# Mixture of experts: transposed features kept as two overlapping 128-row windows, gate started one expert earlier

### What is the reference?

```python
h = h + _L0_ffn_ref(_layernorm(h, axis=-1), ...)

def _L0_ffn_ref(x, w1, b1, w2, b2, down_w, down_b, up_w, gamma, beta):   # H=192, D=256, E=8, TOP_K=2
    logits = _gelu(x @ w1 + b1) @ w2 + b2
    routing = jax.nn.softmax(logits, axis=-1)
    topv, topi = jax.lax.top_k(routing, TOP_K)
    sparse = jnp.sum(jax.nn.one_hot(topi, E) * topv[..., None], axis=-2)
    sparse = sparse / (jnp.sum(sparse, axis=-1, keepdims=True) + EPS)
    z = _gelu(jnp.einsum('bsh,ehd->bsed', x, down_w) + down_b)
    expert_out = jnp.einsum('bsed,edh->bseh', z, up_w)
    moe_out = jnp.einsum('bseh,bse->bsh', expert_out, sparse)
    return _layer_norm(x + moe_out, gamma, beta)
```

### What does the change do?

Before, the 192 features were three pairs of 64-row thirds, (0,1), (2,0), (1,2): three transposes per group of 112 rows, three PSUM copies, and a normalised tile 256 wide so that a pair could be read across its end. Now there are two overlapping windows, rows 0 to 127 and 64 to 191: two transposes, two copies, and a normalised tile 192 wide. The low rest of the last third is one more DVE instruction, and POOL's part has 64 rows in place of 128. On ACT the copies of x's high bits (`high_x`) come after expert 1 in place of expert 2; the first gate product on PE and its gelu on ACT come at expert 3 in place of 4, the second at 4 in place of 5, and the four gate parts on DVE at 4 to 7 in place of 5 to 7 and the end. The exponential on ACT stays at 5, and POOL's `low_x` at 2. The number of matmuls that multiply is unchanged.

```diff
@@ -1066,9 +1066,9 @@
     def ps(name):
         return ctx.enter_context(nc.psum_tensor(name, [128, BANK], F32))
 
-    raw = sb("m_raw", [128, NE * 3 * DH])
-    raw_w1 = sb("m_raw_w1", [128, 3, RH])
-    w_top = [sb(f"m_w_top{a}", [128, 3 * DH]) for a in range(2)]
+    raw = sb("m_raw", [128, NE * 2 * DH])
+    raw_w1 = sb("m_raw_w1", [128, 2, RH])
+    w_top = [sb(f"m_w_top{a}", [128, 2 * DH]) for a in range(2)]
     w1_st = sb("m_w1_st", [128, NL, RH], F32R)
     down_st = sb("m_down_st", [128, NE, NL, DH], F32R)
     up_high = sb("m_up_high", [128, NE, M2, E], F32R)
@@ -1083,9 +1083,9 @@
     lower = sb("m_lower", [TP, NE, NE])
     h_in = [sb(f"m_h{p}", [TP, T, E]) for p in range(2)]
     h_beta = [sb(f"m_hb{p}", [TP, T, E]) for p in range(2)]
-    xn = [sb(f"m_x{p}", [TP, T, E + THIRD]) for p in range(2)]
-    xT = sb("m_xT", [128, 3, N])
-    x_top = sb("m_x_top", [128, 3, N])
+    xn = [sb(f"m_x{p}", [TP, T, E]) for p in range(2)]
+    xT = sb("m_xT", [128, 2, N])
+    x_top = sb("m_x_top", [128, 2, N])
     x_st = [sb(f"m_x_st{p}", [128, 3, N], F32R) for p in range(2)]
     uT = sb("m_uT", [RH, N])
     bst = sb("m_bst", [TP, T, 6])
@@ -1191,9 +1191,9 @@
             eng.wait_ge(semaphore, value)
 
     N_WEIGHTS = 7
-    RAW_PARTS = [4, 4, 2]
-
-    raw_down = raw[:].rearrange("p (n j o) -> p n j o", n=NE, j=3)
+    RAW_PARTS = [2, 2, 2]
+
+    raw_down = raw[:].rearrange("p (n j o) -> p n j o", n=NE, j=2)
     raw_up = raw[:, 0:NE * M2 * E].rearrange("p (n m o) -> p n m o", n=NE, m=M2)
     UP = NE + 1
 
@@ -1207,8 +1207,8 @@
             return which, raw_w, top, [(up_high[:, i - UP], top)], [(up_low[:, i - UP], raw_w, top)]
         raw_w, stack = (raw_down[:, i - 1], down_st[:, i - 1]) if which else (raw_w1[:], w1_st[:])
         size = stack.shape[2]
-        top = w_top[i % 2][:, 0:3 * size].rearrange("p (a o) -> p a o", a=3)
-        high, low = stack_parts(raw_w, top, stack)
+        top = w_top[i % 2][:, 0:2 * size].rearrange("p (a o) -> p a o", a=2)
+        high, low = stack_windows(raw_w, top, stack)
         return which, raw_w, top, high, low
 
     def three_passes(pe, o, left, right, chunks):
@@ -1232,9 +1232,8 @@
                 dma(h_in[p][:], rows, h_loaded[p])
 
             load((0, 0, 0))
-            for j, pair in enumerate(PAIRS):
-                for o, i in thirds(pair):
-                    dma(raw_w1[o, j, :], w1[i], raw_in[0])
+            for j, start in enumerate(WINDOWS):
+                dma(raw_w1[:, j, :], w1[start:start + 128], raw_in[0])
             dma(b1_sb[:], b1.rearrange("(p a) -> p a", a=1), weights_in)
             dma(w2_sb[:], w2, weights_in)
             for m in range(M2):
@@ -1243,9 +1242,8 @@
             for row, tile, size in ((gamma, gamma_bc, E), (beta, beta_bc, E), (b2, b2_bc, NE)):
                 shape = [TP, tile.shape[1], size]
                 dma(tile[:], row.rearrange("(a b o) -> a b o", a=1, b=1).to_broadcast(shape), weights_in)
-            for j, pair in enumerate(PAIRS):
-                for o, i in thirds(pair):
-                    dma(raw_down[o, :, j, :], down_w[:, i, :].rearrange("n p o -> p n o"), raw_in[1])
+            for j, start in enumerate(WINDOWS):
+                dma(raw_down[:, :, j, :], down_w[:, start:start + 128, :].rearrange("n p o -> p n o"), raw_in[1])
             load((1, 0, 1))
             sp.wait_ge(w_low, UP)
             for m in range(M2):
@@ -1312,7 +1310,8 @@
             def low_x(tile):
                 n, k, p = tile
                 pool.wait_ge(x_top_ready, n + 1)
-                nc.gpsimd.tensor_tensor(x_st[p][:, 2, :], xT[:, 2, :], x_top[:, 2, :], ALU.subtract
+                rows = slice(0, THIRD)
+                nc.gpsimd.tensor_tensor(x_st[p][rows, 1, :], xT[rows, 0, :], x_top[rows, 0, :], ALU.subtract
                                         ).then_inc(x_low_ready, 1)
 
             def low_z(e, st):
@@ -1345,17 +1344,17 @@
             def front(u, st):
 
                 n, k, p = st.front
-                bank = fb[(p + u) % 2]
-
-                wait(pe, front_free, 5 * n + u - (1 if u in (1, 2) else 0))
-                if u < 3:
+                bank = fb[u % 2]
+
+                wait(pe, front_free, 4 * n + (0, 0, 2, 3)[u])
+                if u < 2:
                     if u == 0:
                         pe.wait_ge(xn_ready, T * (n + 1))
-                    start = STARTS[u]
+                    start = WINDOWS[u]
                     for t in range(T):
                         last = pe.transpose(bank[0:128, t * TP:(t + 1) * TP], xn[p][:, t, start:start + 128],
                                             ident[0:TP, 0:TP])
-                elif u == 3:
+                elif u == 2:
                     pe.wait_ge(x_high_ready, n + 1)
                     pe.wait_ge(x_low_third, n + 1)
                     pe.wait_ge(x_low_ready, n + 1)
@@ -1372,7 +1371,7 @@
 
             def stacked(o, left, right):
 
-                for i, j in enumerate(RIGHT):
+                for i, j in enumerate(MOVING):
                     last = pe.matmul(o, left[:, i, :], right[:, j, :], start=(i == 0), stop=(i == NL - 1))
                 return last
 
@@ -1411,7 +1410,7 @@
                     if st.experts is not None:
                         down(e, st)
                     if st.front is not None:
-                        for u in ((0, 1), (2,), (), (), (3,), (4,), (), ())[e]:
+                        for u in ((0, 1), (), (), (2,), (3,), (), (), ())[e]:
                             front(u, st)
                     if e == 0 and st.end is not None:
                         up(NE - 1, st.end)
@@ -1425,18 +1424,18 @@
         def _(act):
             def front(u, st):
                 n, k, p = st.front
-                if u == 4:
+                if u == 3:
                     act.wait_ge(gate_step, GATE_OPS * n + 3)
                     nc.scalar.activation(ex[:], shifted[:], ACT.Exp).then_inc(ex_ready, 1)
                     return
-                act.wait_ge(front_ready, 5 * n + u + 1)
-                if u < 3:
+                act.wait_ge(front_ready, 4 * n + u + 1)
+                if u < 2:
                     if u == 0:
                         wait(act, x_low_third, n)
                         wait(act, x_low_ready, n)
-                    ins = nc.scalar.copy(xT[:, u, :], fb[(p + u) % 2][:, 0:N])
+                    ins = nc.scalar.copy(xT[:, u, :], fb[u % 2][:, 0:N])
                 else:
-                    ins = nc.scalar.activation(uT[:], fb[(p + u) % 2][0:RH, 0:N], ACT.Gelu, bias=b1_sb[:, 0:1])
+                    ins = nc.scalar.activation(uT[:], fb[u % 2][0:RH, 0:N], ACT.Gelu, bias=b1_sb[:, 0:1])
                 ins.then_inc(front_free, 1)
 
             def gelu(e, st):
@@ -1458,8 +1457,8 @@
             def high_x(tile):
                 n, k, p = tile
                 act.wait_ge(x_top_ready, n + 1)
-                for rows, j in ((slice(0, 128), 0), (slice(0, THIRD), 1)):
-                    last = nc.scalar.copy(x_st[p][rows, j, :], x_top[rows, j, :])
+                for rows, j, window in ((slice(0, 128), 0, 0), (slice(THIRD, 128), 2, 1)):
+                    last = nc.scalar.copy(x_st[p][rows, j, :], x_top[rows, window, :])
                 last.then_inc(x_high_ready, 1)
 
             def high_weights(first, end):
@@ -1472,13 +1471,13 @@
 
             def step(st):
                 if st.first:
-                    for u in range(3):
+                    for u in range(2):
                         front(u, st)
                     high_weights(0, 1)
                     high_x(st.front)
+                    front(2, st)
+                    high_weights(1, UP)
                     front(3, st)
-                    high_weights(1, UP)
-                    front(4, st)
                     high_weights(UP, UP + NE)
                     return
                 for e in range(NE):
@@ -1486,9 +1485,9 @@
                         gelu(e, st)
                         high_z(e, st)
                     if st.front is not None:
-                        for u in ((0, 1), (2,), (), (), (3,), (4,), (), ())[e]:
+                        for u in ((0, 1), (), (), (2,), (), (3,), (), ())[e]:
                             front(u, st)
-                    if st.front is not None and e == 2:
+                    if st.front is not None and e == 1:
                         high_x(st.front)
 
             act.wait_ge(weights_in, 16 * N_WEIGHTS)
@@ -1512,10 +1511,8 @@
                 dve.wait_ge(pool_own, 2 * n + 2)
                 wait(dve, acc_done, T * NE * (n - 2) + T)
                 for t in range(T):
-                    for o, size in ((E, THIRD), (0, E)):
-                        last = nc.vector.tensor_scalar(xn[p][:, t, o:o + size], h_in[p][:, t, 0:size],
-                                                       mv[:, t, 0:1], rstd[:, t, 1:2], ALU.subtract, ALU.mult)
-                    last.then_inc(xn_ready, 1)
```

(22 more changed lines are left out.)

### What does the profiler show before the change?

The page is one execution under the profiler, slowest core; times in us unless marked ns, Lnnn a source line. Parts: engine busy times, 40 slices in busy tenths (PEclk is TensorE's granted clock), DMA queues, the critical chain, the costliest instruction groups (busy, mean ns, idle before and its releaser), DMA issues. The chain is left out here.

```text
span 4160.5 us, 96149 instructions
## 1 busy us (share of the span) xinstructions
PE 3789.1 (91%) x29983; PEld 2904.9 (70%) x29983; DVE 2855.7 (69%) x6614; ACT 2020.3 (49%) x3838; POOL 1846.6 (44%) x2133
## 2 busy tenths in 40 slices
PE   5986899999999999999999977999999999999998
PEld 4986566555555555555555536888888888888887
DVE  2554566656566666666666637888888888888886
ACT  4653344444444444444444435555555555555554
POOL 0001454444454444444444423555555555555554
PEclk9998799989999999999999988999999999999999
DMA  6562554444444344533444421000000000000000
GB/s 142 139 168 42 63 70 57 65 63 58 56 64 67 56 56 60 68 58 56 64 66 57 61 42 44 21 13 20 13 20 13 20 13 20 13 20 13 20 13 15
DMA packets 273012, 206.89 MB, mean 50 GB/s; under 512 B 25424, under 2 KB 269200, under 8 KB 269200
## 3 DMA queue, kind: packets, MB, share of 16 engines
q1 hardware_dynamic: 268704, 193.08, 28.2%
q10 hardware_dynamic: 4080, 10.48, 0.8%
HBM read 85.65 MB, written 36.47 MB: 29 GB/s over the span
## 5 line engine op out<-in xcount | busy, mean ns | idle before, releaser
L1017 DVE TENSOR_REDUCE a_mx<-a_sm 128x2 f32<-128x546 f32 x768 | 555.6, 723 | 555.5 <-PE a_sm L785 539.8
L1323 POOL TENSOR_TENSOR m_zl<-m_z,m_z_top 128x448 fp32r<-128x448 f32 x312 | 464.7, 1490 | 668.5 <-DVE m_z_top L40 668.5
L1376 PE MATMUL m_hid<-m_x_st,m_down_st 128*128 128x448 f32 x3120 | 699.1, 370 | 0.4 <-issue 0.4
L854 ACT ACTIVATE a_p<-a_st 128x546 f32<-128x546 f32 x768 | 478.3, 623 | 429.7 <-PE a_st L782 277.6
L1376 PEld LDWEIGHTS m_hid<-m_x_st,m_down_st 128*128 128x128 f32 x3120 | 566.4, 190 | 41.1
L1456 ACT CAST m_zh<-m_z_top 128x896 fp32r<-128x896 f32 x312 | 294.6, 944 | 550.7 <-DVE m_z_top L40 550.7
L1218 PE MATMUL m_up_ps<-m_up_low,m_zh 128*112 128x192 f32 x2496 | 461.0, 266 | 78.0 <-POOL m_zl L1323 73.5
L1449 ACT ACTIVATE m_z<-m_hid,m_downb 128x448 f32<-128x448 f32 x624 | 384.4, 636 | 165.8 <-PE m_hid L1376 164.7
L1218 PE MATMUL m_up_ps<-m_up_high,m_zl 128*112 128x192 f32 x2496 | 449.3, 261 | 0.0
L1218 PE MATMUL m_up_ps<-m_up_high,m_zh 128*112 128x192 f32 x2496 | 449.1, 262 | 0.0
L1218 PEld LDWEIGHTS m_up_ps<-m_up_low,m_zh 128*112 128x112 f32 x2496 | 353.4, 178 | 115.5 <-DVE m_acc L1634 96.7
(11 more groups left out here) (170 smaller groups left out, 7170.5 us busy)
## 6 DMA issues: line engine op xcount, KB each, us to landing
a_qst<-a_parts SPq DMA_DIRECT2D x384, 102.4 KB, 4.2
a_kst<-a_parts SPq DMA_DIRECT2D x384, 102.4 KB, 5.0
t_pix<-x SPq DMA_DIRECT2D x24, 1568.0 KB
m_h<-mixed_scratch SPq DMA_DIRECT2D x39, 336.0 KB, 3.2
out<-m_y SPq DMA_DIRECT2D x39, 336.0 KB, 2.9
mixed_scratch<-a_ho SPq DMA_DIRECT2D x64, 192.0 KB
tokens_scratch<-t_tok ACTq DMA_DIRECT2D x8, 1176.0 KB
a_hf<-tokens_scratch SPq DMA_DIRECT2D x64, 96.0 KB
```

What stands on the lines that cost most here:

```text
L854: nc.scalar.activation(prob[h // HG][:, h % HG], st[:, :, 0:NT], ACT.Exp).then_inc(exp_done, 1)
L1017: nc.vector.tensor_reduce(mx[:, :, h], sm[:, :, 0:NT], AX.X, ALU.max).then_inc(max_done, 1)
L1323: nc.gpsimd.tensor_tensor(z_low[e % 2][:, 1, :], z[e % 2][:, 1, :], z_top[e % 2][:, 1, :], ALU.subtract).then_inc(z_low_rest, 1)
L1376: last = pe.matmul(o, left[:, i, :], right[:, j, :], start=(i == 0), stop=(i == NL - 1))
```

### What were the times without the change?

| What | Value |
|---|---|
| time, median of 3 | 4162.53 us |
| the profiled execution: time, span | 4162.26 us, 4160.5 us |
| granted TensorE clock, 2600 to 4100 us | 1.00 of full speed |
| busy in 3200 to 3400 us: PE, DVE, ACT, POOL | 188.8, 173.4, 109.9, 109.7 us |
| period of a tile on PE (a `down(6)` at 3183.88 us, the next tile's at 3225.25 us) | 41.37 us |
| mean of one: ACT `m_xT` copy, ACT `m_x_st` copy | 529, 561 ns |
| mean of one: DVE `m_x` of 192 columns, DVE `m_x_top` of 1344 columns | 571, 850 ns |
| mean of one: POOL `m_zl`, ACT table load | 1490, 1283 ns |

### Did it help?

The edit cost 1.4% of the run time.

The changed kernel takes 4215.27 us (median of 6 runs, 4212.39 to 4234.32), the kernel before 4161.19 us in the same comparison: a ratio of 1.014 (95% interval 1.0117 to 1.0162). It was forecast 0.4% faster and is 1.4% slower. The profiled execution took 4214.99 us, with a span of 4213.2 us.

What follows compares the result with a forecast made beforehand. PE was taken as busy for all but about 2.4 us of each 41.4 us expert tile; terms of -0.55, -0.3, -2.2, +1.5 and +1.1 gave about -0.4 us, times 39, and 2 us less at the start: 4145 us, 8 in 10 between 4118 and 4174.

Steps and rivals of the forecast that it cites:

- The wait was forecast: PE, first gate product right behind down(3): waits for low_x about 1.5 us in every tile, a new wait.
- The transposes, with the waits around them: PE: a third of the transposes leaves, about 0.53 us a tile, and some 0.3 us of wait for the third copy.
- the way to a slower time: Wait for low_x adds fully, chain behind normalisation keeps its length: about +0.5 us a tile, 4182 us; slower 0.21.
- the term for the waits behind it: PE before up(5) and up(6): old waits of 2.2 us a tile go, 1.1 us of new ones come.
- the old waits of 2.2 us: PE idle in the tile read: 0.74 us before up(5), 1.42 before up(6), both ended by POOL's m_zl.
- the first gate part: DVE: about 0.7 us of work that now comes between normalisation and z_top(5).
- The wait before up(6): PE: up(6) expected still to wait about 1 us, as the low_x wait eats nearly all of the DVE gain.
- The gain on DVE: DVE: the 64-column normalisations go, 115.1 us, 3.0 us a tile, so z_top(5) and the chain to up(6) can start earlier.

### Why was the prediction wrong?

**The main cause.** The change put the first gate product of the next tile right behind down(3) on TensorE (PE), where it needs the low rest of x from GpSimd (POOL), and at the same time put ScalarE's (ACT's) copies of the high bits ahead of gelu(2). Those copies wait for DVE, so gelu(2), the split of expert 2 and POOL's low rest of x, which was queued behind that split, all came later. PE waited 1.33 us in each of 30 successive tiles of 43.2 us. With POOL's instruction for x moved ahead of its instruction for expert 2, and nothing else touched, the ratio to the kernel before fell from 1.014 to 1.0004 and the period by 1.48 us. With the high-bit copies alone put back behind gelu(2), it fell to 1.0024. The first edit removes that wait and the second nearly all of it (0.2 us a tile is left), and both leave the others.

**The 1.63 us of a tile.** PE's waits grew from 2.3 to 4.1 us a tile: 1.33 us for POOL's low rest of x, 0.7 us more before the `up` products, 0.3 us less before the transposes. There are also twice as many waits (78 in 31.3 tiles, 150 in 30.1), and each costs some 0.2 us more than its idle time: an estimate from the gate product, which started 1.29 us later for an idle time of 1.13, and from the first two matmuls of `up`, followed after 0.27 us in place of 0.20 when they had waited. With 0.5 us for that, and 0.6 us of transposes off, the sum is 1.7 + 0.5 - 0.6 = 1.6 us.

**The wait was forecast and its size was right.** The prediction gave it 1.5 us a tile against 1.33 measured. The transposes, with the waits around them, were forecast at 0.85 us less a tile and measured 0.6 + 0.3 us less. It had even named as the way to a slower time that the wait adds fully: 0.5 us a tile, 4182 us. That direction came true, and more strongly (1.63 us a tile).

**What failed is the term for the waits behind it.** The prediction held that the old waits of 2.2 us before up(5) and up(6) go and come back as 1.1 us, for it had DVE's work in front of z_top(5) 3.0 us shorter, less 0.7 us for the first gate part. In the tile read there were 0.20 us before up(4), 1.01 before up(5), 1.09 before up(6) and 0.51 before up(7): 2.8 us (2.7 in the mean). The wait before up(6) came as forecast; those before up(5), up(7) and up(4) did not go or are new. Three reasons are seen:

- The gain on DVE was mis-sized. The 64-column normalisations were charged with their mean of 738 ns each, 3.0 us a tile, and the four that remain with 571 ns. Those four measured 957 ns, and DVE's time for all the normalisations fell by 1.09 us a tile (182.6 to 140.0 us). All 312 of the kernel before have a minimum of 298 ns, a median of 369 and a maximum of 1826; the 156 of the changed kernel 366, 374 and 1896. The mean of the 64-column rows was mostly a hold by POOL, whose long instructions run beside them, and it passed to the instructions that are left (read from the trace; no run took this hold away). A mean was read as work.
- The first gate part with its waits then took 0.9 us (the normalisation ends at 3244.01, z_top(5) starts at 3244.91). From the start of the normalisation to z_top(5) it took 4.77 us before and 4.67 after: of the net gain of 2.3 us that was forecast, 0.1 us was left.
- A term was left out. The second gate product, moved from after down(5) to after down(4), now stands before up(3) and takes PE 0.72 us. With the new wait (1.29 us in the tile read) it pushes up(3), its sums and the normalisation back by 2.07 us, as seen from down(2). Measured against down(6), which up(5) follows on PE, z_top(5) starts after 0.43 us before and after 0.74 us now. It was to come earlier and comes later.

The wait before up(7) has its own cause. The gate parts one expert earlier put the equality compare beside POOL's addition of beta, ahead of z_top(7); with that addition alone moved away, up(7) does not wait.

**The gain of the transposes does not become time by itself.** Their work did leave PE as forecast (62.0 to 37.9 us). But PE had little use for it: the kernel with the two windows in the old order was only 0.34% faster, 14 us where 31 were expected, and its mean period only 0.07 us shorter, as PE then waited about 1.0 us before up(0), where it had not waited. There DVE, busy with the last gate parts, set the pace.

**What was not the main cause.** The first gate part on DVE ahead of z_top(5) was a rival: moving the gate parts back to one expert later made the kernel slower, 1.0195 in place of 1.014, so beside the early gate product the earlier parts gain. While POOL adds beta, DVE's equality compare takes 1.84 us in place of 0.41, and moving the addition away gives 1% (1.014 to 1.0044); but the kernel before paid for a like hold. With the addition cut down to almost nothing, the kernel before gained 0.86% as well, and the changed kernel without the hold was still 1.29% behind the one before without it. By the periods the move of the hold is 0.27 of the 1.63 us a tile.

**What stays open.** With POOL's instruction for x moved ahead, the kernel is still 0.38% behind the windows in the old order (1.0004 against 0.9966), with waits of 0.54 to 0.97 us before up(4) to up(7). With POOL's addition of beta moved one expert earlier as well, it takes 0.9925 of the time before, so the two moves on POOL together turn the loss into a gain of 0.75%, more than was forecast for the change. (Not all of that is the change's: the kernel before, with the addition cut down to almost nothing, took 0.9914.) The wait before up(7) is gone in it; 0.20, 1.05 and 1.03 us before up(4), up(5) and up(6) stay. What the place of the second gate product, or the holds on the normalisation, add to them was not tried apart.

### What carries over to other kernels?

When a consumer is moved earlier in a software pipeline, follow each of its producers through its own queue, for each engine takes its instructions in order: here one instruction of 1.1 us on an engine that was idle just before, queued behind another, cost 1.4% of the kernel and was cured by swapping the two. Put down everything that the consumer's new place pushes back as well, here a second product of 0.72 us. Work taken from the busiest engine is a gain only up to the next wait, so measure the period between the same two points of successive tiles and ask which wait will end last there. And before a mean duration is used as the work that goes away, look at the minimum and the median: a mean far above them can be a hold, and a hold can move to the neighbour, as it did here. Busy times of groups that overlap can't be added.

### What did the runs show of the hardware?

A DVE instruction held by POOL shows as busy and long, not as idle. `m_equal` (two inputs in SBUF) took 0.41 us free and 1.84 us when it began inside POOL's addition of 1.82 us. Other DVE instructions beside POOL's were not stretched: in the changed kernel four `m_acc` sums of the experts' outputs, one of whose inputs is in PSUM, took 1.39 us at 3251.76 while POOL ran m_zl(6), and two took 0.74 us at 3239.58 beside a POOL multiplication of 1.86 us, as at any other place. `m_routing`, on 32 columns only, took 1.17 us under the addition and 0.19 us without it, so the hold does not go by the size of the instruction held. Of the four normalisations of the tile at 3240.24 in the changed kernel, two took 0.37 us; the other two took 1.37 and 1.90 us and ended 0.11 and 0.12 us after a POOL instruction that ran beside each.

The Trainium skill, "SBUF — State Buffer", section "Who interferes with whom", states that a VectorE instruction with two SBUF inputs contends with a GpSimd instruction that reads SBUF, and that of two contending instructions the one that issues second blocks until the first is done. By that rule `m_equal` and `m_routing` should end soon after POOL's addition ends, and the trace agrees: in a tile of each kernel they ended 0.28 and 0.04 us after it. By the same section a VectorE instruction with at most one SBUF input, outside the faster modes, is not held, which agrees with `m_acc`.

The hold was longer than the work of the instruction held: 1.0 us a tile for `m_routing` (1.17 - 0.19) and 1.4 us for `m_equal` (1.82 - 0.42). The periods fell by 41.59 - 40.78 = 0.81 us when the addition was cut down in the kernel before, and by 43.22 - 42.06 = 1.16 us when it was moved in the changed one. So some four fifths of the hold reached the time in both kernels, though DVE is busy for only 83 to 87% of such a stretch.
